# Pairwise bilinear interaction: a new order of tiles, x loaded pair by pair, smaller first loads and a last sum taken tile by tile

**Profiler page.** The page is one execution under the profiler, slowest core; times in us unless marked ns, Lnnn a source line. Parts: engine busy times, 40 slices in busy tenths (PEclk is TensorE's granted clock), DMA queues, the critical chain, the costliest instruction groups (busy, mean ns, idle before and its releaser), DMA issues.

```text
span 917.5 us, 12452 instructions
## 1 busy us (share of the span) xinstructions
PE 899.3 (98%) x4800; PEld 339.5 (37%) x4800; DVE 886.5 (97%) x788; ACT 64.0 (7%) x106; POOL 838.8 (91%) x364
## 2 busy tenths in 40 slices
PE   6999999999999999999999999999999999999996
PEld 2333333333333333333333333333333333333332
DVE  5999999999999999999999999999999999999995
ACT  0000000000000000000000000000000000000000
POOL 2899999999889999999978999999997999999997
PEclk9999999999999999999999999999999999999998
DMA  9843342437654524424675454342657435424210
GB/s 358 315 160 130 134 158 84 149 126 288 241 194 156 179 81 165 154 94 149 239 260 184 156 178 137 111 161 84 231 189 279 167 129 180 153 92 149 93 49 34
DMA packets 57225, 150.75 MB, mean 164 GB/s; under 512 B 6352, under 2 KB 6352, under 8 KB 57168
## 3 DMA queue, kind: packets, MB, share of 16 engines
q1 hardware_dynamic: 42048, 122.44, 38.6%
q10 hardware_dynamic: 15120, 27.53, 8.1%
HBM read 122.42 MB, written 27.53 MB: 163 GB/s over the span
## 4 chain that ended last, share of the span: by engine, by line
PE 98%; DMA 1%; issue 1%; DVE 0%; SPq 0%; DVEq 0%; ACT 0%
PE ps L172 76%; PE ps L186 22%; DMA moving<-xv 1%; DVE high L235 0%; DVEq L103 0%; ACT o_blk L266 0%; SPq L288 0%; SPq L295 0%; SPq L300 0%; SPq L280 0%; DVEq L234 0%
## 5 line engine op out<-in xcount | busy, mean ns | idle before, releaser
L257 POOL TENSOR_TENSOR low<-low,high 128x1024 f32<-128x1024 f32 x360 | 838.6, 2371 | 72.2 <-DVE high L235 71.9
L172 PE MATMUL ps<-moving,wT 64*128 64x512 f32 x3120 | 705.9, 600 | 8.1 <-DMA wT<-w 5.2
L172 PEld LDWEIGHTS ps<-moving,wT 64*128 64x128 f32 x3120 | 290.1, 187 | 424.1 <-issue 277.7
L235 DVE TENSOR_TENSOR low<-ps,mult 128x1024 f32<-128x1024 f32 x360 | 436.3, 1212 | 9.7 <-PE ps L172 9.5
L235 DVE TENSOR_TENSOR high<-ps,mult 128x1024 f32<-128x1024 f32 x360 | 435.9, 1211 | 0.0
L186 PE MATMUL ps<-low,pick 128*32 128x512 f32 x1680 | 203.1, 600 | 7.0 <-issue 4.1
L266 ACT ACTIVATE o_blk<-ps 128x512 f32<-128x512 f32 x105 | 62.7, 597 | 850.3 <-PE ps L186 850.3
L186 PEld LDWEIGHTS ps<-low,pick 128*32 128x32 f32 x1680 | 49.4, 109 | 149.0 <-DVE low L235 79.7
L235 DVE TENSOR_TENSOR low<-ps,xo 128x1024 f32<-128x1024 f32 x60 | 71.1, 1212 | 10.9 <-PE ps L172 10.9
L266 ACT ACT_TABLE_LOAD x1 | 1.3, 1283 | 0.7 <-PEq L342 0.7
L218 DVE MEMSET pick<- 128x64 f32 x1 | 0.1, 112 | 0.8 <-PEq L342 0.8
## 6 DMA issues: line engine op xcount, KB each, us to landing
wT<-w SPq DMA_DIRECT2D x156, 320.0 KB, 3.0
xo<-xd SPq DMA_DIRECT2D x60, 512.0 KB, 6.2
out<-o_blk ACTq DMA_DIRECT2D x105, 256.0 KB, 2.1
moving<-xv SPq DMA_DIRECT2D x40, 512.0 KB, 4.5
mult<-xm SPq DMA_DIRECT2D x36, 512.0 KB, 7.3
```

The costliest lines, as they stand in the source:

```text
L172: mm = pe.matmul(ps_slot(v)[:, u, :], wT[rows, v // GROUP % WSLOTS, v % GROUP * P:v % GROUP * P + P], x_pair[rows, :], start=True, stop=True)
L235: dve.tensor_tensor(to, ps_slot(v), by, ALU.mult).then_inc(prod_ready, 1)
L257: pool.tensor_tensor(low[:, j % LOW, :, :], low[:, j % LOW, :, :], high[:, FOLDS[j] % HIGH, :, :], ALU.add).then_inc(fold_ready, 1)
```

**Starting point.**

| what | value |
|---|---|
| measured median | 920.14 us |
| profiled execution, its own time | 919.36 us |
| its span | 917.5 us |
| PE busy | 899.3 us (98%) |
| DVE busy | 886.5 us (97%), 780 products of about 1.21 us |
| POOL busy | 838.8 us (91%), 360 folds of 2371 ns |
| DMA, mean over the span | 164 GB/s; 351 GB/s in the first 20 us |
| `xo` load (512 KB), median from issue to landing | 6.2 us |
| `moving` load (512 KB), the same | 4.5 us |
| PE's waits for DMA in the whole span | 5.2 us for `wT`, 2.5 us for `moving`, once each |

**Reference program.**

```python
# inputs: (2048, 40, 64) float32; param: (64, 780, 64) float32, one 64x64 block for each i < j
rowidx, colidx = _pair_indices(40)          # the 780 index pairs i < j
p = inputs[:, rowidx]
q = inputs[:, colidx]
out = jnp.einsum('bie,fie,bif->bi', p, param, q)
return out[:, None, :]                      # (2048, 1, 780)
```

**Patch.**

- Order of tiles: quads 1, 2 and 3 come first as fold tiles, then the six own tiles of the first two blocks of eight in a row; after quads 5, 7 and 9 follow the three own tiles of their block. A chunk, and so the kernel, now ends with three own tiles.
- `moving` holds ten pairs (256 KB each) in place of four quads, loaded in order of first use. `mult` has 13 buffers in place of 18, and each is loaded at its first use.
- The first group of weights comes in two parts (two slots, then three), and so does the first `mult` buffer.
- The sums of the last group wait for each tile by itself, in place of all four together.

```diff
--- before.py
+++ after.py
@@ -27,8 +27,8 @@
 RING = 4
 GROUP = 5
 WSLOTS = 6
-MOVING = 4
-MULT = 18
+MOVING = 10
+MULT = 13
 LOW = 14
 HIGH = 4
 TILES = 4
@@ -40,10 +40,11 @@
 def chunk_tiles():
 
     out = []
-    for q in range(NQ):
-        out += [("own", q // 2, 1), ("own", q // 2, 2)] if q % 2 else [("own", q // 2, 0)]
+    for q in range(1, NQ):
         for m in range(q):
             out += [("fold", 2 * q, m), ("fold", 2 * q + 1, m)]
+        if q >= 3 and q % 2 == 1:
+            out += [("own", d, k) for d in range(0 if q == 3 else q // 2, q // 2 + 1) for k in range(3)]
     return out
 
 
@@ -65,6 +66,17 @@
              [(2, (0, 3)), (5, (6, 4))]]
 
 
+def pairs_of(tile):
+
+    kind, a, b = tile
+    return (a, a) if kind == "fold" else [(4 * a, 4 * a), (4 * a + 3, 4 * a + 3), (4 * a + 1, 4 * a + 2)][b]
+
+
+PAIRS = list(dict.fromkeys(pair for tile in CHUNK for pair in pairs_of(tile)))
+LAST_TILE = {pair: j for j, tile in enumerate(CHUNK) for pair in pairs_of(tile)}
+NP = len(PAIRS)
+
+
 def pe_order():
 
     out, g = [], 0
@@ -107,7 +119,7 @@
         def sem(name):
             return ctx.enter_context(nc.semaphore(name))
 
-        moving = sb("moving", [P, MOVING, 2, CH])
+        moving = sb("moving", [P, MOVING, CH])
         mult = sb("mult", [P, MULT, 2, CH])
         xo = sb("xo", [P, OWN, 2, CH])
         wT = sb("wT", [P, WSLOTS, GROUP * P])
@@ -121,6 +133,8 @@
 
         const_zero = sem("const_zero")
         const_ready = sem("const_ready")
+        w_first = sem("w_first")
+        mult_first = sem("mult_first")
         moving_ready = [sem(f"moving_ready{i}") for i in range(MOVING)]
         mult_ready = [sem(f"mult_ready{i}") for i in range(MULT)]
         own_ready = [sem(f"own_ready{i}") for i in range(OWN)]
@@ -132,8 +146,8 @@
         sums_out = sem("sums_out")
         stored = [sem(f"stored{i}") for i in range(OUTS)]
 
-        def quad_no(ch, q):
-            return ch * NQ + q
+        def pair_no(ch, pair):
+            return ch * NP + PAIRS.index(pair)
 
         def mult_no(ch, q):
             return ch * (NQ - 1) + q
@@ -142,7 +156,7 @@
             return ch * (NQ // 2 * 3) + 3 * d + k
 
         def moving_of(ch, pair):
-            return moving[:, quad_no(ch, pair // 2) % MOVING, pair % 2, :]
+            return moving[:, pair_no(ch, pair) % MOVING, :]
 
         def ps_slot(v):
             return ps[:, SLOT_AT[v] % RING, :, :]
@@ -160,25 +174,33 @@
                     pe.wait_ge(prod_ready if what == "slot" else sums_out, i + 1)
 
             def wait_w(v):
-                if v % GROUP == 0:
+                if v == 0:
+                    pe.wait_ge(w_first, 16)
+                elif v == 2:
+                    pe.wait_ge(w_ready[0], 16)
+                elif v % GROUP == 0:
                     g = v // GROUP
                     pe.wait_ge(w_ready[g % WSLOTS], 16 * (g // WSLOTS + 1))
 
-            def slot(v, x_low, x_high):
+            def slot(v, ch, pairs):
                 wait_w(v)
                 wait_position_free(SLOT_AT[v])
-                for u, x_pair in enumerate((x_low, x_high)):
+                for u in range(2):
                     rows = slice(64 * u, 64 * u + 64)
                     mm = pe.matmul(ps_slot(v)[:, u, :], wT[rows, v // GROUP % WSLOTS, v % GROUP * P:v % GROUP * P + P],
-                                   x_pair[rows, :], start=True, stop=True)
+                                   moving_of(ch, pairs[u])[rows, :], start=True, stop=True)
                 mm.then_inc(t_ready, 1)
 
             def sums(g):
                 first, end = g * TILES, (g + 1) * TILES
-                pe.wait_ge(prod_ready, FIRST_SLOT[end])
-                pe.wait_ge(fold_ready, FOLDS[end])
                 wait_position_free(SUMS_AT[g])
+                if g < NGROUPS - 1:
+                    pe.wait_ge(prod_ready, FIRST_SLOT[end])
+                    pe.wait_ge(fold_ready, FOLDS[end])
                 for j in range(first, end):
+                    if g == NGROUPS - 1:
+                        pe.wait_ge(prod_ready, FIRST_SLOT[j + 1])
+                        pe.wait_ge(fold_ready, FOLDS[j + 1])
                     s = (j - first) // 2
                     pick = pick4 if NSLOT[j] == 2 else pick2
                     for u in range(2):
@@ -187,25 +209,20 @@
                                        start=s == 0, stop=s == TILES // 2 - 1)
                 mm.then_inc(sums_done, 1)
 
-            def wait_moving(ch, q):
-                n = quad_no(ch, q)
+            def wait_moving(ch, pair):
+                n = pair_no(ch, pair)
                 pe.wait_ge(moving_ready[n % MOVING], 16 * (n // MOVING + 1))
 
             pe.wait_ge(const_ready, 6)
             g = 0
-            for j, (ch, (kind, a, b)) in enumerate(ALL):
-                v = FIRST_SLOT[j]
-                if kind == "fold":
-                    slot(v, moving_of(ch, a), moving_of(ch, a))
-                    slot(v + 1, moving_of(ch, a), moving_of(ch, a))
-                elif b == 0:
-                    wait_moving(ch, 2 * a)
-                    slot(v, moving_of(ch, 4 * a), moving_of(ch, 4 * a))
-                elif b == 1:
-                    wait_moving(ch, 2 * a + 1)
-                    slot(v, moving_of(ch, 4 * a + 3), moving_of(ch, 4 * a + 3))
-                else:
-                    slot(v, moving_of(ch, 4 * a + 1), moving_of(ch, 4 * a + 2))
+            seen = set()
+            for j, (ch, tile) in enumerate(ALL):
+                for pair in pairs_of(tile):
+                    if (ch, pair) not in seen:
+                        wait_moving(ch, pair)
+                    seen.add((ch, pair))
+                for v in range(FIRST_SLOT[j], FIRST_SLOT[j + 1]):
+                    slot(v, ch, pairs_of(tile))
                 if g < NGROUPS and SUMS_AT[g] == SLOT_AT[FIRST_SLOT[j + 1] - 1] + 1:
                     sums(g)
                     g += 1
@@ -243,8 +260,13 @@
                     product(v, low[:, j % LOW, :, :], xo[:, n % OWN, :, :])
                 else:
                     n = mult_no(ch, b)
-                    dve.wait_ge(mult_ready[n % MULT], 16 * (n // MULT + 1))
+                    if j == 0:
+                        dve.wait_ge(mult_first, 16)
+                    else:
+                        dve.wait_ge(mult_ready[n % MULT], 16 * (n // MULT + 1))
                     product(v, low[:, j % LOW, :, :], twice(mult[:, n % MULT, 0, :]))
+                    if j == 0:
+                        dve.wait_ge(mult_ready[0], 16)
                     if f >= HIGH:
                         dve.wait_ge(fold_ready, f - HIGH + 1)
                     product(v + 1, high[:, f % HIGH, :, :], twice(mult[:, n % MULT, 1, :]))
@@ -271,13 +293,12 @@
 
         @block.sync
         def _(sp):
-            def load_moving(ch, q):
-                n = quad_no(ch, q)
+            def load_moving(ch, pair):
+                n = pair_no(ch, pair)
                 if n >= MOVING:
-                    pch, pq = divmod(n - MOVING, NQ)
-                    last = ("own", pq // 2, 2) if pq % 2 == 0 else ("fold", 2 * pq + 1, pq - 1)
-                    sp.wait_ge(t_ready, FIRST_SLOT[tile_no(pch, last) + 1])
-                sp.dma_start(moving[:, n % MOVING, :, :], xv[ch, q]).then_inc(moving_ready[n % MOVING], 16)
+                    pch, i = divmod(n - MOVING, NP)
+                    sp.wait_ge(t_ready, FIRST_SLOT[pch * NT + LAST_TILE[PAIRS[i]] + 1])
+                sp.dma_start(moving[:, n % MOVING, :], xv[ch, pair]).then_inc(moving_ready[n % MOVING], 16)
 
             def load_mult(ch, q):
                 n = mult_no(ch, q)
@@ -285,7 +306,11 @@
                     pch, pq = divmod(n - MULT, NQ - 1)
                     end = tile_no(pch, ("fold", 2 * NQ - 1, pq)) + 1
                     sp.wait_ge(prod_ready, FIRST_SLOT[end])
-                sp.dma_start(mult[:, n % MULT, :, :], xm[ch, q]).then_inc(mult_ready[n % MULT], 16)
+                if n == 0:
+                    sp.dma_start(mult[:, 0, 0, :], xm[ch, q, :, 0, :]).then_inc(mult_first, 16)
+                    sp.dma_start(mult[:, 0, 1, :], xm[ch, q, :, 1, :]).then_inc(mult_ready[0], 16)
+                else:
+                    sp.dma_start(mult[:, n % MULT, :, :], xm[ch, q]).then_inc(mult_ready[n % MULT], 16)
 
             def load_own(ch, d, k):
                 n = own_no(ch, d, k)
@@ -299,16 +324,22 @@
                     sp.wait_ge(t_ready, GROUP * (g - WSLOTS + 1))
                 sp.dma_start(wT[:, g % WSLOTS, :], w[g % NGH]).then_inc(w_ready[g % WSLOTS], 16)
 
+            sp.dma_start(wT[:, 0, 0:2 * P], w[0, :, 0:2 * P]).then_inc(w_first, 16)
+            seen = set()
             for j, (ch, (kind, a, b)) in enumerate(ALL):
-                if kind == "own" and b < 2:
-                    load_moving(ch, 2 * a + b)
+                for pair in pairs_of((kind, a, b)):
+                    if (ch, pair) not in seen:
+                        load_moving(ch, pair)
```

(11 more changed lines are left out.)

**Estimate beforehand.** VectorE and TensorE were taken to bind almost equally, leaving gains only at the ends: 920.1 - 4.5 (head) - 5 (tail) + 5 (`xo` waits) = 915.6 us. With lead absorbing part of the waits, the forecast was 914.5 us, range 909.5 to 919.5.

**After the run.** The edit cost 2.2% of the run time.

The changed kernel takes 939.83 us (median of four runs, 938.75 to 941.12) against 919.88 us before: a ratio of 1.0218, 95% interval 1.02 to 1.0235, so 20 us slower. The profiled execution took 938.75 us, with a span of 936.9 us against 917.5.

What follows compares the result with a forecast made beforehand.

Steps and rivals of the forecast that it cites:

- Both engines bind inside the kernel: Between the ends: VectorE and TensorE bind almost equally and the work is unchanged, so gain comes only at the ends.
- TensorE's sums beside own tiles are bunched: Beside own tiles: TensorE's surplus of sums is bunched but not larger; no time was added for it.
- The head gives 4.5 us: Kernel start: first slot near 4 us instead of 5.25, no gap after it, slow stretch over earlier; gain 4.5 us.
- The tail gives 5 us: Kernel end: no fold, only the last tile's quarter of the sums, about 0.7 us, after its product; gain 5 us.
- Six own tiles on a ring of four: Own runs: the fifth `xo` load waits for the first product; loss 1 to 2 us per chunk, 5 us in all.
- Emptied queues make the transfers quick: Own runs: the fifth `xo` load takes some 4 us on queues that SyncE's waiting has emptied, against its usual 6.2.
- The engines' lead absorbs part of the waits: Own runs: TensorE's and VectorE's lead hides part of the waits, taking the forecast from 915.6 to 914.5 us.
- The worst case, 927 us: Own runs each stall both engines 3.5 us or more, `xo` taking 6.2 us; head gives only 2 us; slower: chance 0.09.

**Why the prediction was wrong.**

The main cause of the 20 us is a wait in the stream of loads. The new order puts six own tiles in a row against a ring of four `xo` buffers. SyncE issues all loads in one order, and stands at the fifth own tile's load until the first own tile's product is done, up to 28.7 us at a time. All pairs and weights behind that load are issued only then, all together: the pair that TensorE needs next in the first chunk is issued at 38.20 us, where with six buffers it is issued at 13.36. TensorE then stands for 5.12, 5.28, 4.45 and 4.05 us in the four chunks, until a pair or weights have landed. With six buffers and nothing else changed the kernel takes 910.73 us in place of 939.83.

- *Both engines bind inside the kernel, and the work there stays the same.* Right: between the head and the tail and outside the own runs VectorE's busy time is equal within half a microsecond in every stretch, for instance 178.19 against 178.17 us from 60 to 240.
- *TensorE's sums beside own tiles are bunched, but cost nothing.* Right: with six buffers the six products take 6.87 us without a gap.
- *The head gives 4.5 us.* The prediction expected TensorE to start near 4 us, without a gap, and to reach full pace sooner. In the changed kernel's trace it gave 3.2 us, by VectorE's work in the first 20 us: the first pair came at 4.96 us. In the trace with six buffers the start was 3.90 us and the gain 4.7 (13.92 against 9.22). The mechanism was right; the size depends on when the first loads land. In the traces of four variants of the changed kernel, whose first loads are the same, TensorE started at 3.80 to 4.11 us; why it was 4.96 in this one is open.
- *The tail gives 5 us, because only the last tile's quarter of the sums, 0.7 us, is left behind the last product.* Right in kind, too large: the time behind the last product fell from 9.34 us to 5.93, 3.4 us. The prediction took GpSimd to be done by then. It runs its last 28 folds without a break at 2.32 us each against VectorE's 2.26 for two products, so it comes out late: its last fold ends 0.7 us after the last product. The last group's sums begin with that fold tile, so all four tiles' sums ran behind it and ended 2.9 us after the last product.
- *Six own tiles on a ring of four cost 1 to 2 us in each chunk, 5 us in all.* This is the step that failed. It saw the place and the wait, and priced only the two late `xo` loads: some 4 us of transfer against 3.4 us until they are wanted. That part was roughly right: with the two loads moved out of the way of the others the kernel took 917.91 us, 7.2 us more than with six buffers. What it dismissed with "weights behind it come late too" was the larger part, and the whole term measured 29.1 us, 7.3 us in a chunk. From 917.91 to 939.83, 21.9 us, are lost mainly because SyncE holds back the next pair and weights until the second own product is done, and then issues them behind 1 MB of `xo` on full queues (329 GB/s at a DMA share of 0.99). The pair of the next quad took 7 us from issue until TensorE moved, where the estimate for the `xo` loads was 4 us. Some of the 21.9 us may belong to the `xo` loads, since VectorE's waits for them were 8.0 us in the changed kernel and 4.2 in that run. But with five buffers, where no product waited for `xo` at all, the kernel still took 926.21 us, 15.5 us more than with six.
- *Emptied queues make the transfers quick.* This held for the first load alone, which was used 3.9 us after its issue (36.70 to 40.63). Emptying the queues had put off all the loads behind, and they then came as one burst: between 38.20 and 43.27 us SyncE issued four pairs and the weights of twenty slots, and the urgent pair had to share the queues with them.
- *The engines' lead absorbs part of the waits.* Not borne out: from 20 to 60 us VectorE was idle for 7.1 us, against 1.1 with six buffers, while TensorE's hole was 5.12 us. The lead is three slots, about 3 us, and the hole is larger. After it the matmuls ran at half pace: in the 4 us after the first hole the granted clock was 0.58 (0.50 in the first two of them, the level of 1.2 GHz), weight loads stood 0.85 us apart in place of 0.43, and a slot took 1.7 us in place of 0.86. VectorE then still had idle times of 1.18 and 0.87 us after the next groups' sums, since TensorE had no lead left.
- *The worst case, 927 us: each own run stalls both engines for 3.5 us or more, with the weights queued behind.* This had the right mechanism, but 3.5 us a chunk was half of what it is: 29.1 us between four and six buffers is 7.3 us a chunk.

The sum with measured terms, for the profiled executions: the head gives 3.2 us, the tail 3.4, and VectorE's idle time between 20 us and its last product grows from 10.9 to 36.0 us, by 25.1. With 0.9 us more of busy time (887.4 against 886.5) that is +19.4 us, the difference of the spans (936.9 - 917.5).

Two places of the Trainium skill bear on this. The Trainium skill, page "DMA: Bandwidth & Descriptors", section "Anatomy of one DMA — SWDGE (gpsimd) path", says that "DMA engines do not wait on semaphores" and that such a wait happens on the issuing sequencer before dispatch. That section is about DMAs issued by GpSimd, but the traces of these loads, issued by SyncE, agree: in the second chunk of the changed kernel SyncE issued nothing for other tiles while it waited, 237.70 to 269.33 us. The page "Perfetto Trace Analysis" of the Trainium skill, section "Identifying Performance Opportunities", says that the same gap, repeated for a stretch on the engine that should be saturated, can mean too little room, for instance too few buffers, for the next tile. Here the gap came once in each of four chunks, and two more buffers removed it.

**What to carry to other kernels.**

When one queue issues all loads in program order, price a wait for a buffer not by the load that waits but by all that stand behind it: how far ahead they were, how many bytes are then issued at once, and what is urgent among them. Before tiles of one kind are put in a row, compare the length of the run with their ring; here a run of six on four buffers cost 29 us, and either two more buffers (910.73 us) or runs of three (911.97 us) brought it back. If the ring can't grow, issue the load that must wait behind those that need not (917.91 us).

**What the runs showed that was not expected.**

The step from four to five buffers was worth 13.6 us and that from five to six 15.5 us, though with five no product waits for `xo` at all. One buffer fewer than the run is long is enough to hold up the stream.

The changed kernel's first hole of 5.12 us was followed by about 3 us at half pace, at a granted clock of 0.50. With five buffers, where TensorE's wait was 2.89 us, the products after it also came 1.7 us apart in its trace (42.82, 44.50, 46.23). There the granted clock was still 0.98 in the 1.1 us after the restart, and 0.53 in the 3.6 us after that. How much of each chunk's 7.3 us is the slow clock was not measured by a run of its own; from the two slots that took 1.7 us in place of 0.86 in the first chunk it is estimated at about 1.7 us.
